# Cross-attention and transformer layer on one core: value matmuls in two halves on 32 columns, score and max matmuls on 64 rows, projections in pieces

**Trace summary.** The page is one execution under the profiler, slowest core; times in us unless marked ns, Lnnn a source line. Parts: engine busy times, 40 slices in busy tenths (PEclk is TensorE's granted clock), DMA queues, the critical chain, the costliest instruction groups (busy, mean ns, idle before and its releaser), DMA issues.

```text
span 1834.4 us, 21369 instructions
## 1 busy us (share of the span) xinstructions
PE 1611.1 (88%) x8390; PEld 607.6 (33%) x8390; DVE 1221.9 (67%) x1438; ACT 1032.7 (56%) x1978; POOL 63.9 (3%) x55
## 2 busy tenths in 40 slices
PE   4777499999999999998999999998898968888899
PEld 1333233233333333333333333332222223332333
DVE  4788855557888888888887887884101046782533
ACT  1110255546777777777776776775655425367433
POOL 7000400000000000000000000000000000000000
PEclk7555555557999999999998998997656558799999
DMA  5120410000002300002300000000004007100000
GB/s 187 52 92 15 69 25 0 1 0 7 1 1 40 39 1 7 1 1 37 42 1 6 1 1 19 1 1 1 1 0 78 0 10 118 44 1 1 1 1 12
DMA packets 25090, 41.98 MB, mean 23 GB/s; under 512 B 4382, under 2 KB 16646, under 8 KB 24350
## 3 DMA queue, kind: packets, MB, share of 16 engines
q1 hardware_dynamic: 24990, 40.62, 11.2%
HBM read 30.90 MB, written 9.70 MB: 22 GB/s over the span
## 4 chain that ended last, share of the span: by engine, by line
PE 70%; DVE 13%; ACT 13%; issue 3%; DMA 0%; ACTq 0%; SPq 0%; DVEq 0%
PE ps L1081 25%; PE ps L1062 25%; ACT PR L606 11%; DVE PM L891 6%; PE ps L1382 3%; PE ps L1351 3%; PE ps L1051 2%; DVE C L998 2%; PE ps L1308 2%; PE ps L1340 2%; DVE C L780 1%; PE ps L1327 1%; PE ps L1182 1%; PE ps L1163 1%; PE ps L1235 1%
## 5 line engine op out<-in xcount | busy, mean ns | idle before, releaser
L606 ACT ACTIVATE PR<-ps 128x512 f32<-128x512 f32 (+2 forms) x1792 | 909.8, 590 | 445.7 <-PE ps L1062 388.4
L891 DVE TENSOR_REDUCE PM<-ps 128x2 f32<-128x1024 f32 (+1 forms) x832 | 944.4, 1180 | 224.4 <-PE ps L1051 221.9
L1051 PE MATMUL ps<-KS,QU 35*128 35x512 f32 (+1 forms) x1664 | 656.5, 528 | 69.4 <-DVE PM L891 61.1
L1062 PE MATMUL ps<-QU,KS 35*128 35x512 f32 x1600 | 652.6, 514 | 72.3 <-ACT PR L606 71.3
L1062 PEld LDWEIGHTS ps<-QU,KS 35*128 35x128 f32 x1600 | 294.6, 214 | 662.7 <-ACT PR L606 469.9
L1081 PE MATMUL ps<-PR,V 128*9 128x512 f32 x3200 | 509.2, 711 | 0.0
L1051 PEld LDWEIGHTS ps<-KS,QU 35*128 35x128 f32 x1664 | 285.8, 216 | 145.9 <-DVE PM L891 99.7
L998 DVE TENSOR_REDUCE C<-ps 128x1 f32<-128x128 f32 (+7 forms) x128 | 91.7, 752 | 31.7 <-PE ps L1310 30.4
L791 DVE RECIPROCAL RD<-ps 128x16 f32<-128x16 f32 x16 | 4.1, 253 | 158.9 <-PE ps L1112 158.8
L721 ACT ACTIVATE PR<-ps,b1c 128x512 f32<-128x512 f32 x64 | 43.9, 687 | 82.5 <-PE ps L1351 82.5
L1081 PEld LDWEIGHTS ps<-PR,V 128*9 128x9 f32 x3200 | 50.4, 90 | 113.1 <-ACT PR L606 89.4
(11 more groups left out here) (153 smaller groups left out, 613.0 us busy)
## 6 DMA issues: line engine op xcount, KB each, us to landing
KS<-kparts SPq DMA_DIRECT2D x24, 400.2 KB
kparts<-K SPq DMA_DIRECT2D x12, 512.0 KB, 3.2
ctxT<-in_ctxT SPq DMA_DIRECT2D x12, 256.0 KB, 5.6
KS<-kparts SPq DMA_DIRECT2D x96, 32.0 KB
flat<-q2parts SPq DMA_DIRECT2D x18, 128.0 KB
flat<-k2parts SPq DMA_DIRECT2D x18, 128.0 KB
QU<-qparts SPq DMA_DIRECT2D x64, 32.0 KB
flat<-in_fc1T SPq DMA_DIRECT2D x1, 2048.0 KB
```

The lines of the kernel that those rows point to most:

```text
L606: act.activation(dst, src, ACT.Exp).then_inc(S["exp_done"], 1)
L891: dve.tensor_reduce(PM[:, 2 * t:2 * t + 2, qb, i], ps[:, bank:bank + 2, 0:cwidth(i)], AX.X, ALU.max)\
L1051: return pe.matmul(ps[:, 2 * (n % 2) + r, 0:cwidth(i)], QU[row, u % 3, t, qb * P:(qb + 1) * P], keys[g % 2][row, t, i * CW:i * CW + cwidth ...
L1062: pe.matmul(ps[:, score_bank(n), :], keys[(u // NHALF) % 2][row, t, kt * P:(kt + 1) * P], QU[row, u % 3, t, :], start=True, stop=True, til ...
```

**Timings so far.**

| what | value |
|---|---|
| median of 3 runs | 1827.9 us (1826.6 to 1832.69) |
| the profiled execution, its own time | 1836.41 us |
| its span | 1834.4 us |
| PE busy | 1611.1 us (88%) |
| VectorE (DVE) busy | 1221.9 us (67%) |
| ScalarE (ACT) busy | 1032.7 us (56%) |
| mean granted PE clock | 0.807 |
| chain that ended last | PE 70%, DVE 13%, ACT 13% |

**Task.**

```python
# x: (1, 1024, 128), ctx: (1, 6404, 128), 16 heads of 8, float32
nx = layernorm(x)
q, k, v = nx @ Wq + bq, ctx @ Wk + bk, ctx @ Wv + bv          # cross-attention, 1024 queries on 6404 keys
x = x + softmax(q k^T / sqrt(8)) v @ Wo + bo
nx = layernorm(x)
q, k, v = split(layernorm(nx, l1w, l1b) @ Wqkv + bqkv)         # causal self-attention, 1024 on 1024
z = nx + causal_softmax(q k^T / sqrt(8)) v @ Wo2 + bo2
n2 = layernorm(z, l2w, l2b)
return x + z + moe(n2)                                         # top 2 of 8 experts, gelu, width 512
```

**Modification.** Six things. (1) The value matmuls of a key tile are issued in two halves of 256 queries, one after the first two score tiles and one after the other two. (2) Their weights are 32 columns wide instead of 9, here and in the causal attention; the 23 further columns are the neighbouring values and are written to accumulator rows that nothing reads. (3) Score and max matmuls take all 64 rows of their half of the array instead of 35; the keys hold ones in the further rows and the queries zeros. (4) Key and value projections are issued in pieces of 256 keys and of 128 keys between the max tiles, and VectorE's low part of keys and queries has a place of its own in the order. (5) The first store and staging of the queries are issued by ScalarE's queue instead of SyncE's. (6) ScalarE loads the table of the square root early, and the zeroing of the accumulator bank is gone.

```diff
 def order1():
-    items = [("ln", 0), ("nx", 0), ("k", 0), ("xt", 0), ("k", 1), ("q", 0), ("k", 2), ("k", 3)]
+    key_pieces = lambda c: [("kp", c, 0), ("kp", c, 1), ("k", c)]
+    items = [("ln", 0), ("nx", 0)] + key_pieces(0) + [("xt", 0), ("kl", 0)] + key_pieces(1) + [("q", 0), ("ql", 0)]
...
             items += slot(0, c, x)
-            if x == 1 and c + 4 < CHUNKS:
-                items.append(("k", c + 4))
+            if c + 4 < CHUNKS:
+                items += {0: key_pieces(c + 4)[:1], 1: key_pieces(c + 4)[1:], 4: [("kl", c + 4)]}.get(x, [])
+            if x >= 2 and x - 2 < tiles:
+                items.append(("vp", c, x - 2))
...
             a, b = take(1), take(1)
+            before = ("values",) + ((u, kt - 1) if kt else (u - 1, KT - 1))
             items += [("score", u, kt, 0)] + a[:1] + [("score", u, kt, 1)] + a[1:]
+            if kt or u:
+                items.append(before + (0,))
             items += [("score", u, kt, 2)] + b[:1] + [("score", u, kt, 3)] + b[1:]
             items += held
             held.clear()
             if kt or u:
-                items.append(("values", u, kt - 1) if kt else ("values", u - 1, KT - 1))
+                items.append(before + (1,))
...
-        V = sb("V", [P, KT, H, VC])
+        Vf = sb("Vf", [P, KT * H * VC + 32])
+        V = Vf[:, 0:KT * H * VC].rearrange("p (t h c) -> p t h c", t=KT, h=H)
...
-                    pool.memset(keys[0][64 * r + TERMS:64 * r + ROWS, :, c * CW:c * CW + cwidth(c)].bitcast(F32), 1.0)\
+                    pool.memset(keys[0][64 * r + TERMS:64 * r + 64, :, c * CW:c * CW + cwidth(c)].bitcast(F32), 1.0)\
                         .then_inc(S["key_ones"], 1)
...
+                if what == "ql" and u == 0:
+                    queries_out(act, 0)
+                    queries_in(act, 0)
...
             def max_half(u, n, i, qb, t, r):
-                row = slice(64 * r, 64 * r + ROWS)
+                row = slice(64 * r, 64 * r + 64)
...
             def score_tile(u, kt, h):
-                row = slice(64 * r, 64 * r + ROWS)
+                row = slice(64 * r, 64 * r + 64)
...
-            def values(u, kt):
-
-                pe.wait_ge(S["exp_done"], SPU * u + (HG if kt == 0 else 1 + HG * (kt + 1)))
...
+            def values(u, kt, part):
+
+                a, w = part * QH // 2, QH // 2
+                if part == 0:
+                    pe.wait_ge(S["exp_done"], SPU * u + (HG if kt == 0 else 1 + HG * (kt + 1)))
...
                 for h in range(HG):
-                    i = pe.matmul(ps[32 * h:32 * h + VC, ACC, :], V[:, kt, (u // NHALF) * HG + h, :],
-                                  PR[:, (KT * u + kt) % STEP, h, :], start=(kt == 0), stop=False,
-                                  skip_group_check=True, tile_position=(0, 32 * h))
-                i.then_inc(S["av_done"], 1)
+                    v0 = (kt * H + (u // NHALF) * HG + h) * VC
+                    i = pe.matmul(ps[32 * h:32 * h + 32, ACC, a:a + w], Vf[:, v0:v0 + 32],
+                                  PR[:, (KT * u + kt) % STEP, h, a:a + w], start=(kt == 0 and part == 0), stop=False,
+                                  skip_group_check=True, tile_position=(0, 32 * h))
+                if part:
+                    i.then_inc(S["av_done"], 1)
```

More of the change, by code:

```diff
@@ L77, in order1 @@
 def order1():
-    items = [("ln", 0), ("nx", 0), ("k", 0), ("xt", 0), ("k", 1), ("q", 0), ("k", 2), ("k", 3)]
-    halves = {1: ("ln", 1), 2: ("nx", 1), 3: ("xt", 1), 4: ("q", 1)}
+    key_pieces = lambda c: [("kp", c, 0), ("kp", c, 1), ("k", c)]
+    items = [("ln", 0), ("nx", 0)] + key_pieces(0) + [("xt", 0), ("kl", 0)] + key_pieces(1) + [("q", 0), ("ql", 0)]
+    items += [("kl", 1)] + key_pieces(2) + [("kl", 2)] + key_pieces(3) + [("kl", 3)]
+    halves = {1: ("ln", 1), 2: ("nx", 1), 3: ("xt", 1), 4: ("q", 1), 5: ("ql", 1)}
     slot = lambda u, i, x: [(w, u, i) + divmod(x, PAIRS) for w in ("hi", "lo")]
     for c in range(CHUNKS):
+        tiles = min(4, KT - 4 * c)
         for x in range(QB * PAIRS):
             items += slot(0, c, x)
-            if x == 1 and c + 4 < CHUNKS:
-                items.append(("k", c + 4))
-            if x == 3 and c in halves:
+            if c + 4 < CHUNKS:
+                items += {0: key_pieces(c + 4)[:1], 1: key_pieces(c + 4)[1:], 4: [("kl", c + 4)]}.get(x, [])
+            if x >= 2 and x - 2 < tiles:
+                items.append(("vp", c, x - 2))
+            if x == 1 + tiles:
+                items.append(("v", c))
+            if x == 6 and c in halves:
                 items.append(halves[c])
-            if x == 5:
-                items.append(("v", c))
     items += [("parts", 0), ("vt", 0)]
@@ L130, in order1 @@
                 items.append(("sqrt", SQRT_AT.index(kt)))
-    return items + [("values", UNITS - 1, KT - 1), ("end", UNITS - 1), ("out", UNITS - 1)]
+    return items + [("values", UNITS - 1, KT - 1, x) for x in range(2)] + [("end", UNITS - 1), ("out", UNITS - 1)]
 WAY_AT = (5, 8, 20, 23)
@@ L140 @@
 output_use = lambda u: USE1["out", u]
-PROJ = [x for x in ITEMS1 if x[0] in ("k", "v", "vt", "nx", "xt")]
+PROJ = [({"kp": "k", "vp": "v"}.get(x[0], x[0]), x[1]) for x in ITEMS1
+        if x[0] in ("vt", "nx", "xt") or x[0] in ("kp", "vp") and x[2] == 0]
 PROJ_USE = {x: n for n, x in enumerate(PROJ)}
@@ L390, in build @@
             q_l p1_ready p1_free max_parts shift_rows shift2_rows s_ready exp_done av_done acc_copied
-            acc_zero chain y_ready nx_ready nxt_psum nxt_ready q2_proj k2_proj v2_proj ot_psum ot_ready
+            warm_set chain y_ready nx_ready nxt_psum nxt_ready q2_proj k2_proj v2_proj ot_psum ot_ready
             q2_f32 q2_p1 q2_r1 q2_p2 q2_p3 k2_f32 k2_p1 k2_r1 k2_p2 k2_p3 v2_out q2stored k2stored q2_in0
@@ L417, in build, with queries_out, queries_in @@
             PORTS[1].append((7, S["post_psum"], c, S["post_read"], c))
+        def queries_out(eng, half):
+            eng.wait_ge(S["q_l"], half + 1)
+            q = slice(half * QH, (half + 1) * QH)
+            eng.dma_start(qparts[:, :, q].rearrange("j p n -> p j n"), q3[:, :, q].bitcast(F32))\
+               .then_inc(S["q3stored"], 16)
+            eng.wait_ge(S["q3stored"], 16 * (half + 1))
+        def queries_in(eng, u):
+            g, half = divmod(u, NHALF)
+            for i in range(SPLIT):
+                src = qparts[i, g * HG * HD:(g + 1) * HG * HD, half * QH:(half + 1) * QH]\
+                    .rearrange("(t r d) n -> r d t n", t=PAIRS, d=HD)
+                for j in range(SPLIT):
+                    for r in range(2):
+                        row = 64 * r + (SPLIT * j + i) * HD
+                        eng.dma_start(QU[row:row + HD, u % 3, :, :].bitcast(F32), src[r]).then_inc(qu_in[u % 3], 16)
         block = ctx.enter_context(nc.Block())
@@ L441, in _ @@
                     put(identb[:, :], A["identb"], S["const_in"])
[L443 to L452, removed]
             def stage_keys(g, a, w, s):
@@ L483, in first_stage @@
                 stage_keys(0, c * CW, cwidth(c), first_keys[c])
[L485 to L490, removed]
             store_keys(0)
             first_stage(0)
-            store_queries(0)
-            stage_queries(0)
             for c in range(1, CHUNKS):
@@ L500, in _ @@
                 if c == 7:
-                    store_queries(1)
-                    stage_queries(1)
-                    stage_queries(2)
+                    queries_out(sp, 1)
+                    queries_in(sp, 1)
+                    queries_in(sp, 2)
             first_stage(CHUNKS - 1)
-            sp.wait_ge(S["ones_set"], 5 + 2 * HG)
+            sp.wait_ge(S["ones_set"], 6 + 2 * HG)
             stage_tail()
@@ L538, in _ @@
                 if u + 3 < UNITS:
-                    stage_queries(u + 3)
+                    queries_in(sp, u + 3)
                 if u % NHALF == NHALF - 1 and u // NHALF + 2 < NG:
@@ L570, in _ @@
                 for r in range(2):
-                    pool.memset(keys[0][64 * r + TERMS:64 * r + ROWS, :, c * CW:c * CW + cwidth(c)].bitcast(F32), 1.0)\
+                    pool.memset(keys[0][64 * r + TERMS:64 * r + 64, :, c * CW:c * CW + cwidth(c)].bitcast(F32), 1.0)\
                         .then_inc(S["key_ones"], 1)
             pool.wait_ge(S["key_ones"], 2 * CHUNKS)
+            pool.memset(Vf[:, KT * H * VC:], 0.0).then_inc(S["ones_set"], 1)
             pool.memset(V[:, :, :, HD:VC], 1.0).then_inc(S["ones_set"], 1)
@@ L576, in _ @@
             pool.memset(TK[:, :, :, :].bitcast(F32), 0.0).then_inc(S["ones_set"], 1)
-            pool.wait_ge(S["ones_set"], 5)
+            pool.wait_ge(S["ones_set"], 6)
             for h in range(HG):
@@ L587, in _ @@
             for r in range(2):
-                pool.memset(keys[1][64 * r + TERMS:64 * r + ROWS, :, :].bitcast(F32), 1.0).then_inc(S["key_ones"], 1)
+                pool.memset(keys[1][64 * r + TERMS:64 * r + 64, :, :].bitcast(F32), 1.0).then_inc(S["key_ones"], 1)
             for u in range(UNITS - 3):
@@ L606, in exp_tile @@
```

(55 more changed lines are left out.)

**Outcome.** New time over old: 0.8762, so faster.

The kernel after takes 1602.66 us (median of 4 runs, 1595.32 to 1606.94) against 1827.25 us for the kernel before, timed beside it (1825.83 to 1832.69). The ratio is 0.8762, interval 0.8723 to 0.8801. That is 225 us less, where 138 were forecast, and it lies outside the range of the prediction.

What follows compares the result with a forecast made beforehand. PE was taken to bound the woven stages at clock 0.50, VectorE and ScalarE together at full clock. Sum: 1828 - 67 - 55 - 12 - 15 + 10 = 1689 us; predicted 1690 us, range 1610 to 1785.

Steps and rivals of the forecast that it cites:

- Clock: Woven stages at clock 0.50: full clock for most of them, first stretch 67 us less, last unit's scores 55 less.
- dips of the clock between units: Short falls of PE's clock between units: their removal was to give about 12 us.
- Which part raises the clock: Woven stages: filling both 35 of 64 rows and 9 of 32 columns was expected to bring full clock.
- Halves: Value matmuls per key tile: maybe 0.3 us more, but scores and maxima out earlier into idle time; 10 us lost.
- Last unit: Its scores, about 1300 to 1475 us: 2.4 us a key tile against 3.85, 65 us less, 55 counted.
- The first 225 us: Start of the kernel, mostly VectorE's: a faster PE and the spread projections give about 15 us.
- The strongest other way: Clock ignores rows and columns; doubled value matmuls cost 0.1 us on 400 key tiles: about 1868 us; slower had 0.11.

**Why the prediction was too small.**

The cause of the measured 225 us is two gains of similar size. Filling the 64 rows of the score and max matmuls took most of the half-speed stretches away: with that alone the kernel took 1697.7 us, 137 less than the kernel before timed beside it. Cutting the value matmuls in two halves gave about 100 more: rows, columns and halves together took 1602.8 us, rows and columns without halves 1704.4.

- **Clock, right in size.** The prediction said that a fuller array brings PE to full clock in the first of the eight units and in the last, worth 67 + 55 us, and that dips of the clock between units were worth 12. With the rows alone filled, the first unit lost 71.3 us, the last 52.1 and the units between 13.7: 137 us against 134.
- **Which part raises the clock, half right.** It gave rows and columns the credit together. With 35 rows put back in the kernel after, it took 1705.8 us and its first unit ran at 0.50 with PE busy all the time. With 9 columns put back it took 1585.6 us, at full clock in the first unit. There the rows did it. The 32 columns cost 17 to 27 us: a weight load took 108 ns instead of 88, a key tile 2.47 us instead of 2.42. In the last unit the rows are not the only way: with halves alone, at 35 rows, that unit took 138.1 us instead of 202.3, and part of it ran at full clock.
- **Halves, wrong, and this is the step that failed.** The prediction put the halves at "10 us lost": up to 0.3 us more PE work for each key tile, about balanced by idle time won on the other engines. Measured, they gained 101.6 us. A whole burst kept the next score back for 0.98 us; a half keeps it back for 0.57 us (300.38 to 300.95), so that two cost 0.16 us more, not 0.3. The prediction also took VectorE and ScalarE for the engines that set the pace at full clock. The chain of the kernel before at 500 us goes from value burst to score to exponent and back in 2.65 us, with no row maximum in it; cutting the burst shortened just that round. VectorE's share of idle time fell from 12% to 3%. The row that was read for the prediction, 32.3 us of idle time in 260, bounded that gain at 12% of the 851 us of units two to seven, about 106 us. That idle time was named and not entered in the sum. Of the 101.6 us, these six units gave 61.4, the first unit 9.4 and the last 29.0.
- **Last unit.** It has no row maxima left, so VectorE's idle time says nothing of it. At full clock 25 us held 39 exponents there with whole bursts (64 rows alone) and 46 with halves. With the rows alone its clock also fell to 0.53 for 25 us, so a part of what the halves brought there is clock again; how much was not taken apart.
- **The first 225 us, too much.** 15 us were forecast and 8.7 measured. The clock stayed at 0.50 from 25 to about 212 us even with 64 rows, and VectorE was the busiest engine, 182 of 225 us. The projections in pieces made no difference that can be measured: the kernel without them, without the other queue and without the early square root table took 1602.8 us.
- **The strongest other way.** It was that the clock does not answer to rows and columns, and that halves cost 0.1 us a key tile, 1868 us. Both parts are refuted: 1697.7 us with the rows alone, and about 100 us gained by the halves.

With the halves entered at 102 us gained rather than 10 lost, the sum would have been 1828 - 67 - 55 - 12 - 15 - 102 = 1577 us. Three small terms bring it to about 1597, near the measured 1603: 7 us for the 32 columns with whole bursts (1704.4 against 1697.7), the 6.5 us that the part behind the last unit grew by, and the 6 us too many for the first stretch.

**What to carry to other kernels.**

Look at the granted clock beside PE's busy share: where an engine is busy all the time and still at 0.50, idle rows of the array are a suspect, and rows of ones times zeros are a cheap trial, since they add no columns and no instructions. When two consumers of PE each idle a tenth of the time at full clock, look at what the longest run of matmuls between their tiles holds back, and cut it. Their idle time is a bound on the gain in that stage, and it belongs in the sum: here 106 us, of which 61 were won. Take apart a change that fills several things at once: here one of the two fillings was pure cost. Look at single executions too: the kernel with halves and 35 rows was as fast as 1695 us in one run and took 1776 in another, and in the slow one the clock fell behind a pause of 2 us and stayed down for a whole unit.

**What the runs showed of the hardware.**

- PE busy 25.00 of 25 us did not bring the full clock, for some 200 us on end, with 35 rows in use in score and max matmuls; with 64 rows, the rest unchanged, the clock was 1.00 for the same work. The Trainium skill, "TensorE: Matmul & The Clock Gate", section "What's actually happening", says that the gate follows how busy PE has been recently. This case's trace does not agree with that where busy is read as the profile's busy time: 25.00 of 25 us at 0.50. Whether rows that hold zeros on both sides would do as well was not tried.
- With 35 rows, full speed once reached was kept for the same work at the same number of rows. In the kernel before, the full clock came about 432 us, behind the tail and end matmuls between two units, which use 128 rows and 128 columns; that these raised it was not tried.
- With halves alone, at 35 rows, PE, ScalarE and VectorE paused for about 2 us (PE 1.94 us, up to 846.75). The clock was 0.50 from 849 us on and came back only about 1018 us, though PE did not rest in between. In the kernel after, with 64 rows, it fell behind a pause of 2.23 us (up to 526.15) and was at 1.00 again by 534 us. The four runs of the kernel with halves alone took 1695 to 1776 us, with mean clocks of 0.838 to 0.794.
- A weight load of 128 columns took 185 ns with 35 rows and 185 ns with 64 rows at full clock, and those of 9 and 32 columns took 88 and 108 ns. The Trainium skill, "TensorE: Matmul & The Clock Gate", section "LDWEIGHTS (loading the stationary operand)", says that the columns count and the rows do not; the trace agrees.
- From 25 to about 212 us the clock stayed at 0.50 with 64 rows too. PE was busy 163.5 of the first 225 us; why the clock stayed down was not tried. In the first 25 us of the kernel before the clock was 1.00 with PE busy 9.38 us.
